# A graph layer and a mixture of experts on one core: the stages between them merged, routing in bulk, a queue of 56 columns

## The diff under test

The third block is dissolved: its work stands at the end of the second. Neighbour, norm and gate run as one software pipeline over the 25 tiles, unrolled, with the variance and the deviation of each tile on their own; a node without edges reads a row of zeros in place of a mask on ScalarE. The normed tiles are kept in `x2_all`, which lies where b1 goes, so b1 is loaded after they are stored; b2 and the early W2 parts are loaded between the tiles. The top 2 are found by maxima over all tiles at once. The queue has 56 columns, one for each tile of the expert loop, and its one-hots are made for 12 and for 13 tiles at a time, the second rows' distances by GpSimd. In the expert block GpSimd reads its indices straight from the queue, and its 56 turns are written out.

```diff
@@ -101 @@
-        run_dram = nc.dram_tensor("running_max", (P * COLS, D), F32).ap()
+        run_dram = nc.dram_tensor("running_max", (P * COLS + 1, D), F32).ap()
@@ SyncE, end of the second block @@
+                for n in range(NT):
+                    sp.wait_ge(s_x1, n + 1)
+                    if n < NT - 1:
+                        sp.dma_start(tile_of(out_v, n), xs[:, n, 0:D]).then_inc(s_x1s, 16)
...
+                    if n == 1:
+                        sp.dma_start(b2_s.rearrange("p e h -> p (e h)"),
+                                     b2.rearrange("e h -> (e h)").partition_broadcast(P)).then_inc(s_w, 16)
+                    e = n // W2_EVERY
+                    if n % W2_EVERY == W2_EVERY - 1 and e < EARLY:
+                        sp.dma_start(w2_p[:, e:e + 1], w2_split[e:e + 1].rearrange("e p k -> p e k"))\
+                          .then_inc(s_w, 16)
+                sp.wait_ge(s_wd, 1)
+                sp.dma_start(x2_v, x2_all).then_inc(s_x2s, 16)
+                sp.wait_ge(s_hf, 1)
+                sp.dma_start(w2_p[:, EARLY:NEXP - LATE], w2_split[EARLY:NEXP - LATE].rearrange("e p k -> p e k"))\
+                  .then_inc(s_w, 16)
+                sp.wait_ge(s_x2s, 16)
+                sp.dma_start(b1_s.rearrange("p e h -> p (e h)"),
+                             b1.rearrange("e h -> (e h)").partition_broadcast(P)).then_inc(s_w, 16)
+                sp.wait_ge(s_x1s, 16 * NT)
@@ GpSimd @@
+                for n in range(NT):
+                    if n >= NG:
+                        pool.wait_ge(s_ntp, n - NG + 1)
+                    pool.indirect_dma_start(ng[:, n % NG, :], None, run_dram,
+                                            bass.IndirectOffsetOnAxis(end_i[:, n:n + 1], 0),
+                                            bounds_check=last_row, oob_is_err=False).then_inc(s_ng[n % NG], 16)
...
+                for a, b in HALVES:
+                    each = [P, b - a, P]
+                    pool.tensor_tensor(distance[:, a:b, :], half_h[:, 0, 1, a:b].unsqueeze(2).to_broadcast(each),
+                                       iota_h[:, :].unsqueeze(1).to_broadcast(each), ALU.subtract).then_inc(s_ds, 1)
@@ ScalarE @@
+                evac_n(0)
+                for n in range(NT + 1):
+                    if n:
+                        deviation(n - 1)
+                    if n + 1 < NT:
+                        evac_n(n + 1)
+                    if n:
+                        evac_x2(n - 1)
...
+                for h, (a, b) in enumerate(HALVES):
+                    act.wait_ge(s_ds, h + 1)
+                    act.activation(distance[:, a:b, :], distance[:, a:b, :], ACT.Abs).then_inc(s_da, 1)
+                    act.wait_ge(s_da, h + 1)
+                    act.activation(oh_row[:, 1, a:b, :], distance[:, a:b, :], ACT.Relu, scale=-1.0,
+                                   bias=ones[:, 0:1]).then_inc(s_or, 1)
@@ VectorE @@
+                def invert(n):
+                    dve.wait_ge(s_std2, n + 1)
+                    dve.reciprocal(rstd2[:, n:n + 1], rstd2[:, n:n + 1]).then_inc(s_rstd2, 1)
+
+                def norm(n):
+                    dve.wait_ge(s_rstd2, n + 1)
+                    dve.tensor_scalar(x2_all[:, n, 0:D], xs[:, n, 0:D], mean_var2[:, n, 0:1], rstd2[:, n:n + 1],
+                                      ALU.subtract, ALU.mult).then_inc(s_x2, 1)
+
+                def add(n):
+                    dve.wait_ge(s_ny, n + 1)
+                    dve.tensor_tensor(xs[:, n, 0:D], xs[:, n, 0:D], ps[:, 4 + n % 2, 0:D], ALU.add).then_inc(s_x1, 1)
+                    dve.wait_ge(s_x1, n + 1)
+                    dve.bn_stats(st2[:, n, :], xs[:, n, 0:D]).then_inc(s_nst, 1)
+                    dve.wait_ge(s_nst, n + 1)
+                    dve.bn_aggr(mean_var2[:, n, :], st2[:, n, :]).then_inc(s_var2, 1)
+                for n in range(NT + 1):
+                    if n:
+                        invert(n - 1)
+                        norm(n - 1)
+                    if n < NT:
+                        add(n)
...
+                for c, logits in ((0, lg), (1, lg2)):
+                    link(dve.tensor_reduce(top[:, c], logits, AX.X, ALU.max))
+                    link(dve.tensor_tensor(cand, logits, wide(top[:, c]), ALU.is_equal))
...
+                for a, b in HALVES:
+                    each = [P, b - a, P]
+                    dve.tensor_tensor(oh_row[:, 0, a:b, :], half_h[:, 0, 0, a:b].unsqueeze(2).to_broadcast(each),
+                                      iota_h[:, :].unsqueeze(1).to_broadcast(each), ALU.is_equal)
+                    each = [P, b - a, MOE_TILES]
+                    for c in range(2):
+                        last = dve.tensor_tensor(oh_col[:, c, a:b, :],
+                                                 half_h[:, 1, c, a:b].unsqueeze(2).to_broadcast(each),
+                                                 iota_h[:, 0:MOE_TILES].unsqueeze(1).to_broadcast(each), ALU.is_equal)
+                    link(last)
+                    for c in range(2):
+                        last = dve.tensor_tensor(oh_col[:, c, a:b, :], oh_col[:, c, a:b, :],
+                                                 code_h[:, a:b].unsqueeze(2).to_broadcast(each), ALU.mult)
+                    last.then_inc(s_oq, 1)
@@ TensorE @@
+                turn(0)
+                for n in range(NT + 2):
+                    if n + 1 < NT:
+                        turn(n + 1)
+                    if n < NT:
+                        product(n)
+                    if 1 <= n <= NT:
+                        turn2(n - 1)
+                    if n >= 2:
+                        gate(n - 2)
...
+                for h, (a, b) in enumerate(HALVES):
+                    pe.wait_ge(s_oq, h + 1)
+                    pe.wait_ge(s_or, h + 1)
+                    for n in range(a, b):
+                        for c in range(2):
+                            last = pe.matmul(ps[:, TQ, 0:MOE_TILES], oh_row[:, c, n, :], oh_col[:, c, n, :],
+                                             start=(n + c == 0), stop=(n == NT - 1 and c == 1))
@@ the expert block: GpSimd, and the first waits of VectorE and TensorE @@
+                for n in range(RING):
+                    gather(n)
+                for n in range(MOE_TILES):
                     pool.wait_ge(s_yw, n + 1 + CREDIT)
-                    settle(pool)
...
+                    if n + RING < MOE_TILES:
+                        gather(n + RING)
+                    add_rows(n)
...
                 low_x(0, 0, 0)
                 low_x(0, 1, 1)
+                dve.wait_ge(s_w, W_LOADS * 16)
                 bias_h(0, 0, first_expert(dve))
...
                     if it is FIRST and u == 0:
                         pe.wait_ge(s_w2, 16)
+                        pe.wait_ge(s_w, W_LOADS * 16)
```

More of the change, by code:

```diff
@@ L186, in gnn_moe @@
         ng = carve([NG, D])
-        x2_ring = ng
-        ngm = carve([2, D])
+        x2T = carve([2, KD, P])
+        st2 = carve([NT, 6])
+        mean_var2 = carve([NT, 2])
+        rstd2 = carve([NT])
         lg = carve([NT, NEXP])
-        mx = carve([NT, NEXP])
-        mi = carve([NT, NEXP], U32)
-        ids = carve([NT, 2])
+        lg2 = carve([NT, NEXP])
+        top = carve([2, NT])
+        first = carve([2, NT])
+        order = carve([NEXP])
+        cand = carve([NT, NEXP])
         oh = carve([2, NT, NEXP])
         member = carve([NT, NEXP])
+        assert at[0] <= ARENA - LATE * KH * D
+        at[0] = ARENA - LATE * KH * D
         pos = carve([NT, NEXP])
         prod = carve([2, NT, NEXP])
-        diff = carve([NT])
         th = carve([NT])
@@ L200, in gnn_moe @@
         nowhere = carve([NT])
-        slot_i = carve([2, NT], I32)
[L202 to L220, removed]
+        half_i = carve([2, 2, NT], I32)
+        half_h = carve([2, 2, NT], F16)
+        code_h = carve([NT + 1], F16)
+        w12 = carve([2, NT])
+        assert at[0] <= ARENA - 4 * D
+        at[0] = ARENA - 4 * D
+        cum = carve([NEXP, NT])
+        again = carve([NEXP, NT])
+        m_cmp = carve([MOE_TILES, NEXP - 1])
+        tiles_i = carve([NEXP], I32)
+        tiles = carve([3, NEXP])
+        slot_i = carve([2, NT], I32)
+        assert at[0] <= ARENA
         assert end_edges <= ARENA - 4 * D
@@ new lines, in _, with by_tile @@
+                link = linker(dve, s=s_r, count=qr)
+                ok = valid[:, 0:NT]
+                link(dve.tensor_scalar(nowhere, ok, -NOWHERE, NOWHERE, ALU.mult, ALU.add))
+                dve.tensor_copy(code_h[:, 0:NT], code[:, :])
+                dve.memset(again, 1.0)
+                link(dve.tensor_scalar(order, iota_r[:, 0:NEXP], -1.0, float(NEXP), ALU.mult, ALU.add))
+                link(dve.memset(again[:, :, 0:1], 0.0))
+                def by_tile(t):
+                    return t.rearrange("p (t e) -> p t e", e=NEXP)
@@ new lines, in _, with wide @@
+                each = [P, NT, NEXP]
+                def wide(t):
+                    return t.unsqueeze(2).to_broadcast(each)
```

(142 more changed lines are left out.)

415 lines of the change are left out of this document (94 added, 321 removed).

## The program it belongs to

```python
def _L0_gnn_ref(feat, weight, src, dst, W_pool, b_pool, W_self, b_self, W_neigh, b_neigh):
    n = feat.shape[0]                                   # 3125 nodes of 256
    h = jax.nn.relu(feat @ W_pool.T + b_pool)
    m = h[src] * weight                                 # 53125 edges, sorted by dst
    neigh = jax.ops.segment_max(m, dst, num_segments=n)
    deg = jax.ops.segment_sum(jnp.ones((src.shape[0],), feat.dtype), dst, num_segments=n)
    neigh = jnp.where((deg > 0)[:, None], neigh, jnp.zeros((), feat.dtype))
    return feat @ W_self.T + b_self + (neigh @ W_neigh.T + b_neigh)

def _L0_ffn_ref(x, Wg, bg, W1, b1, W2, b2):             # 8 experts, 256 -> 1024 -> 256
    xf = x.reshape(-1, D)
    gate_logits = xf @ Wg + bg
    top_w, top_i = jax.lax.top_k(gate_logits, TOP_K)    # 2 of 8
    top_w = jax.nn.softmax(top_w, axis=-1)
    w_dense = jnp.sum(jax.nn.one_hot(top_i, E, dtype=xf.dtype) * top_w[..., None], axis=1)
    out = jnp.zeros_like(xf)
    for e in range(E):
        h = jax.nn.gelu(xf @ W1[e] + b1[e], approximate=False)
        out = out + w_dense[:, e:e + 1] * (h @ W2[e] + b2[e])
    return out.reshape(B, L, D)

x = x + _L0_gnn_ref(_layernorm(x, axis=-1), edge_weight1, src, dst, ...)
x = x + _L0_ffn_ref(_layernorm(x, axis=-1)[None], ...)[0]
```

## The kernel as it stood

| | |
|---|---|
| median of three runs | 1129.29 us |
| profiled execution, its own time | 1130.63 us |
| span of the profile | 1128.9 us |
| PE busy | 742.1 us (66%) |
| DVE busy | 714.5 us (63%) |
| ACT busy | 510.8 us (45%) |
| POOL busy | 658.6 us (58%) |
| 780 to 1129 us: PE busy, granted clock | 335.03 of 349 us, 0.99 |

### Profiler output for the unedited kernel

How to read it: one execution, slowest core, us unless ns; L and a number is a source line. 1 busy time by engine, 2 the same in 40 slices (tenths; PEclk the granted TensorE clock), 3 DMA queues, 4 the chain that set the end, 5 groups by cost and what they waited for, 6 DMA issues and landing times. The chain is left out here.

```text
span 1128.9 us, 21250 instructions
## 1 busy us (share of the span) xinstructions
PE 742.1 (66%) x4061; PEld 488.0 (43%) x4062; DVE 714.5 (63%) x2114; ACT 510.8 (45%) x1102; POOL 658.6 (58%) x707
## 2 busy tenths in 40 slices
PE   5743434344343444666662579439999999999995
PEld 3522212122222222333331449116777777777773
DVE  4676759678696698767765353855555555555653
ACT  2424435434453364545543345424555555545452
POOL 7767777777776777777775540023444445454542
PEclk8955555555555555555555695559999999999998
DMA  8867777686776877667765357511222222222210
GB/s 249 292 209 236 229 282 253 234 293 224 283 277 197 297 259 267 221 229 222 233 228 167 107 199 301 194 56 30 36 36 37 41 40 43 42 43 42 37 19 1
DMA packets 80047, 188.64 MB, mean 167 GB/s; under 512 B 14235, under 2 KB 44818, under 8 KB 77678
## 3 DMA queue, kind: packets, MB, share of 16 engines
q1 hardware_dynamic: 45692, 114.00, 27.9%
q0 software_dynamic: 32400, 71.75, 25.1%
q10 hardware_dynamic: 1890, 2.27, 0.6%
HBM read 105.30 MB, written 84.57 MB: 168 GB/s over the span
## 5 line engine op out<-in xcount | busy, mean ns | idle before, releaser
L715 POOL DMA_INDIRECT arena<-h_rows,arena x383 | 417.2, 1089 | 130.0 <-issue 85.7
L941 DVE SCALAR_TENSOR_TENSOR arena<-arena 128x256 f32<-128x256 f32 x416 | 199.1, 479 | 126.2 <-ACT arena L784 91.2
L784 ACT ACTIVATE arena<-arena 128x256 f32<-128x256 f32 x416 | 189.5, 499 | 121.3 <-DMA arena<-h_rows,arena 110.3
L1695 PE MATMUL ps<-arena,xs 128*128 x1344 | 156.4, 273 | 2.2 <-DVE xs L1635 2.2
L1672 PE MATMUL ps<-arena,xs 128*128 x672 | 155.9, 382 | 0.9 <-DVE xs L1616 0.9
L1695 PEld LDWEIGHTS ps<-arena,xs 128*128 128x128 f16 x1344 | 130.3, 98 | 31.1 <-issue 6.7
L1499 POOL DMA_INDIRECT xs<-ffn_in,xs x56 | 59.2, 1057 | 127.9 <-ACT xs L1603 117.9
L1635 DVE SCALAR_TENSOR_TENSOR xs<-ps,sh,xs 128x512 f16<-128x512 f32 x112 | 78.9, 747 | 86.0 <-ACT xs L1596 86.0
L1587 ACT ACTIVATE xs<-xs 128x512 f32<-128x512 f32 x112 | 70.6, 630 | 102.1 <-DVE xs L1626 100.5
L952 DVE TENSOR_SCALAR arena<-arena 128x128 bf16<-128x128 bf16 x416 | 110.8, 266 | 0.0
L1518 POOL DMA_INDIRECT out_dram<-xs x56 | 88.0, 1572 | 32.4 <-issue 16.1
(11 more groups left out here) (269 smaller groups left out, 1187.4 us busy)
## 6 DMA issues: line engine op xcount, KB each, us to landing
running_max<-arena SPq DMA_DIRECT2D x104, 512.0 KB, 3.4
arena<-in_L_ffn_W_dram SPq DMA_DIRECT2D x16, 1024.0 KB, 6.6
w_parts<-arena SPq DMA_DIRECT2D x8, 1024.0 KB, 10.3
arena<-h_rows,arena POOLq DMA_INDIRECT x383, 3.8
arena<-w_parts SPq DMA_DIRECT2D x1, 5120.0 KB, 28.3
arena<-in_L_ffn_b_dram SPq DMA_DIRECT2D x1, 4096.0 KB, 14.2
early_columns<-arena SPq DMA_DIRECT2D x4, 896.0 KB, 4.7
ffn_in<-xs SPq DMA_DIRECT2D x1, 3300.0 KB, 11.9
```

Source lines behind the costliest of these rows:

```text
L715: pool.indirect_dma_start(gath[:, s, :], None, h_dram, bass.IndirectOffsetOnAxis(idxg[:, k, s:s + 1], 0), bounds_check=last_h, oob_is_err= ...
L784: act.activation(run[:, k, s, :], gath[:, s, :], ACT.Copy, scale=col(w_e, g * G + s)).then_inc(s_scaled, 1)
L941: dve.scalar_tensor_tensor(out=run[:, k, s, :], in0=before, scalar=col(flag, g * G + s), in1=run[:, k, s, :], op0=ALU.add, op1=ALU.max).th ...
L1695: last = pe.matmul(ps[:, YP + u % 2, 0:D], hidT[:, a, c, :], w.rearrange("p a d -> p (a d)"), start=(c + a + b == 0), stop=(c == KH - 1 an ...
```

## A guess before measuring

Engines work one after another between segment scan and TensorE-bound expert loop, so savings there move the end one for one: minus 15, 5, 8, 2 and 3, plus 4, sum minus 29, so 1100 us (1084 to 1116).

## Measured

Run time went down by 2.8%.

The changed kernel takes 1097.51 us (median of four runs, 1096.04 to 1100.23) against 1130.08 us before, a ratio of 0.9715 with a 95% interval of 0.969 to 0.9739. The profiled executions span 1094.3 and 1128.9 us, 34.6 us apart.

What follows compares the result with a forecast made beforehand.

Steps and rivals of the forecast that it cites:

- Merged pipeline: Neighbour, norm and gate tiles before the expert loop: 61 us with filling instead of 76, minus 15 us.
- The rival in which the merged pipeline gets half the clock: Neighbour, norm and gate tiles take 4.4 us each, 110 us for 25; end near 1149 us; chance of slower 0.05.
- Top 2: Routing on VectorE: about ten operations on 200 elements replace 75 small ones, minus 5 us.
- One-hots of the queue: Queue loop after routing: 22 us becomes 14 in bulk, with GpSimd and ScalarE helping, minus 8 us.
- Tables and columns: After routing, the table chain moves under TensorE's work and the queue shrinks from 200 to 56 columns: minus 2 us.
- Block boundary and index copies: One block boundary and GpSimd's copies ahead of the first gather go: minus 3 us.
- b1 loaded late: b1 loads only after the gate input is stored; the first bias may wait for its 4 MB: plus 4 us.

## Afterwards

### Why the prediction came out right, and which terms were off

The forecast was 1100 us, 1084 to 1116; measured were 1097.51 us. The largest term, the merge of the two per-tile passes, was right in its mechanism. That the total came within 3 us is partly luck: of the smaller terms two gave less than forecast and three more, and the misses made up for each other in part.

The main cause of the gain, its largest single part, is the merge of the two per-tile passes, and what the merge brings is TensorE's full clock. Before, the 25 norm and gate tiles ran alone, TensorE full for 30 us at a granted clock of 0.50 (1.2 GHz). In the merged pipeline the clock was 1.00 (2.4 GHz) from 640 to 680 us. With the passes taken apart again, and the loads of b2 and of the early W2 parts behind the neighbour tiles as before the change, the kernel took 1108.16 us: by the medians the merge is worth 10.7 of the 32.6 us, and by the stretches of the two traces 15.1 (74.8 and 59.7 us). The clock accounts for about as much. With an unneeded matmul behind every second gate tile the separate pass was granted 1.00 and fell from 30.7 to 24.2 us although it did more; by estimate a plain tile takes 0.74 us there, where it took 1.17 at half clock, so some 11 us over 25 tiles. With these matmuls and the late loads the separate passes came to 1101.22 us, in an interval that overlaps the changed kernel's. That it is worth anything beyond the clock to let the two kinds of tile overlap was not shown.

The loads are a second use of the merge. The change spread them among the neighbour tiles; in the merged pipeline no engine waited for a gather from 632 us on. With the passes taken apart and the loads left among the neighbour tiles the kernel took 1119.06 us, 10.9 us more than with the loads behind them.

The other 22 us of the gain are there without the merge. The stages from the first routing instruction to the queue's read-out are 10.7 us shorter, the start of the stretch and the way to the first product 5.5. The rest is mostly in the neighbour tiles, which lost their index copies and masks: standing alone, with the late loads, they took 44.1 and 39.6 us in two runs, against 46.2 before (first gather to first norm). No run tried these parts one by one.

Point by point:

- **Merged pipeline, forecast 15 us less.** It was 18.0 less (77.7 to 59.7 us). The step was right in its mechanism: turn and gate were priced at half their time because of the full clock, 2.2 us for a tile, and measured was one tile every 2.05 us, with VectorE's order and TensorE nearly level. Why the clock would be full it did not argue. Two sizes were off and offset each other: the 25 tiles were put at 58 us, though 25 x 2.2 is 55, and took 51.2, while the filling was put at 3 us and took 8.5, as the first add came 6.8 us behind the first gather. The rival in which the merged pipeline gets half the clock and ends at 1149 us did not come about.
- **Top 2, forecast 5 us less; 1.9 measured for the routing up to the slots (14.3 to 12.4 us).** This term was mis-sized: the forecast counted 75 small instructions and not their time. MAX8 and the searches ran back to back and took 5.3 us for all 25 tiles; the eleven chained operations that replace them took 4.4 us.
- **One-hots of the queue, forecast 22 to 14 us, 8 less; measured 20.0 to 15.5, 4.5 less.** Two of the missing 3.5 us are a misread length: 22 us was the length of a window from 722 to 744 us, while the old loop ran from 720.3 to 740.3. That 15.5 came near 14 is luck, for the step let GpSimd's distances run beside VectorE, and they did not. VectorE's first two column compares took 6.94 us, ending 0.7 us behind GpSimd's last subtraction, and 1.62 us in the kernel in which VectorE made those one-hots itself; the stretch was then 13.6 us. So 5.3 us were lost waiting for the helper, and VectorE's own work was 10.1. The Trainium skill has this under "SBUF — State Buffer", sections "Who interferes with whom" and "Summary: rules for kernel authors": VectorE with two SBUF inputs and a GpSimd instruction that reads SBUF contend, and the one issued second is blocked until the first finishes. The trace agrees: two compares of 672 elements, issued behind a subtraction, took about 3.5 us each and ended 0.7 us behind it.
- **Tables and columns, forecast 2 us less; 4.3 measured (8.1 to 3.8 us).** The forecast had the table chain move under TensorE's work, but TensorE's part beside it was only 1.40 us. More came from VectorE's instructions, 29 before and 16 after: six that count tiles moved ahead into the slot chain, and seven, five of the old index table and two of the read-out, fell away.
- **Block boundary and index copies, forecast 3 us less; 5.5 measured.** 3.0 us came at the start of the stretch, where GpSimd now takes 2.3 us instead of 5.6 from its last store to the first gather, and 2.5 us at the start of the experts, where 1.8 us went between its memset and the first gather.
- **b1 loaded late, forecast 4 us more; nothing measured.** The load was issued at 704.05 us, took 14.9 us, and was in place 8 us before the first bias at 727.24 us. The step added the transfer's time without placing its end against the instruction that needs it.

The misses on the gain's side (3.1 and 3.5 us too much for top 2 and one-hots) and on the other (3.0, 2.3, 2.5 and 4 us too little) left a forecast of 29 against 34.5 us in the spans and 32.6 in the medians.

### What to carry to other kernels

A pass of short matmuls can keep TensorE full and still run at half clock. Here interleaving it with the matmuls of a neighbouring pass went with the full clock, which by estimate accounts for about all that the merge gained, so read the granted clock of each stretch before counting what overlap is worth. Spread loads only where the work beside them does not wait for its own gathers: here they cost nothing under the gate pass, held up no gather's user in the merged pipeline, and cost about 11 us under a neighbour pass that stood alone. Take a stage apart with everything else back where it stood: the first such kernel left the loads among the neighbour tiles and made the merge look twice as large. Before giving GpSimd a share of VectorE's elementwise work, check whether the two read SBUF at the same time; and count small instructions by their time, not their number.

### What the runs showed of the hardware that was not expected

- TensorE stood at a granted clock of 0.50 while its records show it busy for 29.07 of 30 us with transposes and 8-column products. One 128x256 f32 matmul behind every second tile, and four ahead of the first, went with a clock of 1.00 over the pass (24.2 us with 12 more matmuls in the loop, against 30.7 without). The Trainium skill, "TensorE: Matmul & The Clock Gate", section "What's actually happening", calls the throttled clock the default, which activity releases; the trace agrees that more work brought the full clock.
- VectorE's instructions and GpSimd's took turns as wholes. In the stretch of the one-hots a compare of VectorE ended at 699.15 us, GpSimd's subtraction of 1,536 elements at 701.75, a compare at 702.47, the subtraction of 1,664 elements at 705.30, and the next compare at 706.01. Counted from end to end the two subtractions took 2.60 and 2.83 us, 1.7 ns an element in both, though their own records say 4.22 and 3.57; the compares took 0.72 and 0.71 us, where alone they take 0.81.
- The neighbour pass with its loads put off took 44.1 us in one run and 39.6 us in another whose program is the same up to there. TensorE's waits for gathers, 13.0 and 8.6 us, make up the difference; why single gathers landed 2 us late stays open. The first neighbour gather, too, came anywhere from 621.2 to 625.3 us in kernels that are the same up to it, so a difference of 3 us between two traces should be placed in a stage before it is believed.
